# Empty tiles of a routed-expert stage placed behind short experts, with the two weight streams parted at an expert boundary

### Which function is being tuned?

```python
scores = sigmoid(x @ router_w.T)                   # 16 experts
_, topk_idx = top_k(scores + e_bias[None, :], 4)   # each token goes to 4 of them
topk_w = take_along_axis(scores, topk_idx, axis=1); topk_w /= topk_w.sum(-1)
...
gu = x @ gu_w.T                                    # per expert: 2048 -> 2 x 768
g, u = split(gu, 2, axis=1)
y = silu(g) * u @ d_w.T                            # 768 -> 2048
acc + c[:, None] * y                               # c: 0 where the expert isn't chosen
...
routed + shared                                    # one shared expert for all tokens
```

### What was edited?

Three things are changed. The positions at which experts begin (`cex`) are moved: an empty tile is put behind each expert of two tiles as long as empty tiles remain in its stream, one more behind the first expert of the second stream, and the second stream begins with expert 8 where both halves fit (24 and 23 tiles). The number of tiles stays 47. A tile's expert is then found from the experts' first tiles. And eight of the casts are issued during the output projection instead of at the end of the mixer.

```diff
-NPRE = NPRO + 62 * NPP
+NPRE = NPRO + 58 * NPP
...
                 for part in PRECAST[NPRO + (2 * (i - 1) + half) * NPP:
-                                    NPRO + (2 * i - 1 + half) * NPP]:
+                                    NPRO + (2 * i - 1 + half) * NPP] if i < 30 else []:
                     precast(gpsimd, din, wc, hand, part)
...
         load_w2(gpsimd, din, hand, 1)
+        for part in PRECAST[NPRE:NPRE + 4]:
+            precast(gpsimd, din, wc, hand, part)
         for og in range(2, 4):
             gpsimd.wait_ge(s_mm, 8 * (og - 1))
             load_w2(gpsimd, din, hand, og)
-        late = PRECAST[NPRE:]
-        for g in range(18, 30):
+            for part in PRECAST[NPRE + 4:NPRE + 8] if og == 2 else []:
+                precast(gpsimd, din, wc, hand, part)
+        late = PRECAST[NPRE + 8:]
+        for g in range(18, 18 + len(late) // 2):
             gpsimd.wait_ge(s_mm, g)
             for part in late[2 * (g - 18):2 * (g - 17)]:
                 precast(gpsimd, din, wc, hand, part)
-        for part in late[24:]:
-            precast(gpsimd, din, wc, hand, part)
...
+            Tm, N23, fit, T = cut[:, 0:1], cut[:, 1:2], cut[:, 2:3], cut[:, 3:4]
+            slackA, slackB, nA = cut[:, 4:5], cut[:, 5:6], cut[:, 6:7]
+            T8 = cex[:, 8:9]
...
+            s_v.up(vector.tensor_reduce(Tm, n16[:, :], axis=AX, op=ALU.max))
+            s_v.up(vector.tensor_scalar(two[:, :], c16[:, :], 2.0, None, op0=ALU.is_equal))
+            m = s_v.up(vector.tensor_scalar(N23, cin[:, 15:16], -23.0, None, op0=ALU.add))
...
+            s_v.up(vector.tensor_reduce(pre[:, :], g16[:, :, :], axis=AX, op=ALU.add))
...
+            s_v.up(vector.tensor_scalar(slackA, T, -1.0, 24.0, op0=ALU.mult, op1=ALU.add))
+            s_v.up(vector.tensor_tensor(slackB, T, N23, op=ALU.subtract))
...
+            m = s_v.up(vector.tensor_scalar(dA[:, :], pre[:, :], slackA, None, op0=ALU.min))
+            vector.wait_ge(s_v.h, m)
+            m = s_v.up(vector.scalar_tensor_tensor(pre[:, :], pre[:, :], nA, gtT[:, :],
+                                                   op0=ALU.subtract, op1=ALU.add))
+            vector.wait_ge(s_v.h, m)
+            m = s_v.up(vector.tensor_scalar(pre[:, :], pre[:, :], slackB, slackA,
+                                            op0=ALU.min, op1=ALU.add))
...
+            m = s_v.up(vector.scalar_tensor_tensor(cex[:, :], pre[:, :], fit, cex[:, :],
+                                                   op0=ALU.mult, op1=ALU.add))
+            vector.wait_ge(s_v.h, m)
+
             m = s_v.up(vector.tensor_tensor(
-                t16[:, :, :], _bc(cin[:, :], 1, 48),
+                t16[:, :, :], _bc(cex[:, :], 1, 48),
                 crt[:, 0:48].unsqueeze(2).to_broadcast([128, 48, 16]), op=ALU.is_le))
...
-            m = s_v.up(vector.tensor_scalar(tef[:, :], tef[:, :], 15.0, None, op0=ALU.min))
+            m = s_v.up(vector.tensor_scalar(tef[:, :], tef[:, :], 1.0, None, op0=ALU.subtract))
```

More of the change, by code:

```diff
@@ L1184, in experts @@
     cin = small("cin", [128, 16], F32, 64)
+    cut = small("cut", [128, 8], F32, 32)
+    two = small("two", [128, 16], F32, 64)
+    late = small("late", [128, 16], F32, 64)
+    gtT = small("gtT", [128, 16], F32, 64)
+    pre = small("pre", [128, 16], F32, 64)
+    dA = small("dA", [128, 16], F32, 64)
     posk = small("posk", [128, 4, 8], F32, 128)
@@ L1604, in order @@
             vector.wait_ge(s_v.h, m)
+            Tm, N23, fit, T = cut[:, 0:1], cut[:, 1:2], cut[:, 2:3], cut[:, 3:4]
+            slackA, slackB, nA = cut[:, 4:5], cut[:, 5:6], cut[:, 6:7]
+            T8 = cex[:, 8:9]
+            m = s_v.up(vector.scalar_tensor_tensor(n16[:, :], cex[:, :], 24.0, cex[:, :],
+                                                   op0=ALU.is_le, op1=ALU.mult))
+            vector.wait_ge(s_v.h, m)
+            s_v.up(vector.tensor_reduce(Tm, n16[:, :], axis=AX, op=ALU.max))
@@ new lines, in order @@
+            s_v.up(vector.tensor_scalar(two[:, :], c16[:, :], 2.0, None, op0=ALU.is_equal))
+            m = s_v.up(vector.tensor_scalar(N23, cin[:, 15:16], -23.0, None, op0=ALU.add))
+            vector.wait_ge(s_v.h, m)
+            s_v.up(vector.tensor_mul(g16[:, :, :], _bc(two[:, :], 1, 16), tri))
+            s_v.up(vector.tensor_tensor(fit, N23, T8, op=ALU.is_le))
+            m = s_v.up(vector.tensor_tensor(T, T8, Tm, op=ALU.subtract))
+            vector.wait_ge(s_v.h, m)
+            m = s_v.up(vector.scalar_tensor_tensor(fit, T8, 24.0, fit, op0=ALU.is_le, op1=ALU.mult))
@@ new lines, in order @@
+            vector.wait_ge(s_v.h, m)
+            s_v.up(vector.tensor_reduce(pre[:, :], g16[:, :, :], axis=AX, op=ALU.add))
+            m = s_v.up(vector.scalar_tensor_tensor(T, T, fit, Tm, op0=ALU.mult, op1=ALU.add))
+            vector.wait_ge(s_v.h, m)
+            s_v.up(vector.tensor_tensor(fit, N23, T, op=ALU.is_le))
+            s_v.up(vector.tensor_scalar(slackA, T, -1.0, 24.0, op0=ALU.mult, op1=ALU.add))
+            s_v.up(vector.tensor_tensor(slackB, T, N23, op=ALU.subtract))
+            s_v.up(vector.tensor_scalar(late[:, :], cex[:, :], T, None, op0=ALU.is_ge))
@@ new lines, in order @@
+            s_v.up(vector.tensor_scalar(gtT[:, :], cex[:, :], T, None, op0=ALU.is_gt))
+            m = s_v.up(vector.scalar_tensor_tensor(n16[:, :], cex[:, :], T, two[:, :],
+                                                   op0=ALU.is_lt, op1=ALU.mult))
+            vector.wait_ge(s_v.h, m)
+            s_v.up(vector.tensor_reduce(nA, n16[:, :], axis=AX, op=ALU.add))
+            m = s_v.up(vector.tensor_scalar(dA[:, :], pre[:, :], slackA, None, op0=ALU.min))
+            vector.wait_ge(s_v.h, m)
@@ new lines, in order @@
+            m = s_v.up(vector.scalar_tensor_tensor(pre[:, :], pre[:, :], nA, gtT[:, :],
+                                                   op0=ALU.subtract, op1=ALU.add))
+            vector.wait_ge(s_v.h, m)
+            m = s_v.up(vector.tensor_scalar(pre[:, :], pre[:, :], slackB, slackA,
+                                            op0=ALU.min, op1=ALU.add))
+            vector.wait_ge(s_v.h, m)
+            m = s_v.up(vector.tensor_tensor(pre[:, :], pre[:, :], dA[:, :], op=ALU.subtract))
+            vector.wait_ge(s_v.h, m)
@@ L1606, in order @@
+            m = s_v.up(vector.tensor_mul(pre[:, :], pre[:, :], late[:, :]))
+            vector.wait_ge(s_v.h, m)
+            m = s_v.up(vector.tensor_add(pre[:, :], pre[:, :], dA[:, :]))
+            vector.wait_ge(s_v.h, m)
+            m = s_v.up(vector.scalar_tensor_tensor(cex[:, :], pre[:, :], fit, cex[:, :],
+                                                   op0=ALU.mult, op1=ALU.add))
+            vector.wait_ge(s_v.h, m)
             m = s_v.up(vector.tensor_tensor(
-                t16[:, :, :], _bc(cin[:, :], 1, 48),
+                t16[:, :, :], _bc(cex[:, :], 1, 48),
```

### What does the profiler show before the change?

The page is one execution under the profiler, slowest core; times in us unless marked ns, Lnnn a source line. Parts: engine busy times, 40 slices in busy tenths (PEclk is TensorE's granted clock), DMA queues, the critical chain, the costliest instruction groups (busy, mean ns, idle before and its releaser), DMA issues.

```text
span 2610.5 us, 35564 instructions; the slowest of 8 cores (2555.5 to 2610.5 us)
## 1 busy us (share of the span) xinstructions
PE 2145.5 (82%) x11962; PEld 1022.6 (39%) x11962; DVE 1118.5 (43%) x1989; ACT 969.0 (37%) x1611; POOL 552.0 (21%) x557
## 2 busy tenths in 40 slices
PE   2769999999999996799879867594857594898897
PEld 1434444444444442344434423242323242344443
DVE  4568888887888885122443111020101020121121
ACT  2657777777777875000201212121201021222221
POOL 0101222222121211010011123241312241343241
PEclk9879999999999997899989979797978797999999
DMA  7699999999999999969777899979999979947726
GB/s 190 163 116 125 130 128 132 126 131 127 130 128 132 126 128 201 146 111 165 272 198 135 173 199 191 203 166 206 184 198 193 208 163 211 191 86 166 176 48 163
DMA packets 109728, 415.32 MB, mean 159 GB/s; under 512 B 34208, under 2 KB 50976, under 8 KB 91616
## 3 DMA queue, kind: packets, MB, share of 16 engines
q0 software_dynamic: 91136, 347.79, 79.7%
q1 hardware_dynamic: 18416, 65.25, 8.0%
HBM read 1015.83 MB, written 155.78 MB: 449 GB/s over the span
## 4 chain that ended last, share of the span: by engine, by line
PE 49%; DMA 33%; another core or an unknown queue 6%; DVE 3%; issue 3%; ACT 2%; SPq 1%; POOL 1%; DVEq 0%; ACTq 0%; POOLq 0%
PE pq L427 15%; DMA PD<-wdn,g_wrb 12%; PE pq L1370 12%; DMA wt<-w1p 11%; PE pS L1433 5%; PE pY L1433 4%; PE pS L1079 4%; PE pq L1079 4%; DMA PG<-wc,g_wrb 4%; DMA out<-yb,idxS 2%; DMA PD<-wc 1%; DMA PG<-wgb,g_wrb 1%; DMA xf<-xin 1%; PE pT L1395 1%
## 5 line engine op out<-in xcount | busy, mean ns | idle before, releaser
L427 PE MATMUL pq<-xln,wt 128*128 128x512 bf16 x3184 | 723.4, 381 | 16.9 <-DMA wt<-w1p 13.2
L1370 PE MATMUL pq<-PG,xTm 128*128 128x512 bf16 x2256 | 548.0, 392 | 92.6 <-DMA PG<-wgb,g_wrb 66.6
L427 PEld LDWEIGHTS pq<-xln,wt 128*128 128x128 bf16 x3184 | 300.9, 98 | 366.5 <-issue 42.4
L1433 PE MATMUL pS<-PD,hTm 128*128 128x512 bf16 x660 | 218.6, 416 | 182.5 <-DMA PD<-wdn,g_wrb 173.8
L1370 PEld LDWEIGHTS pq<-PG,xTm 128*128 128x128 bf16 x2256 | 218.0, 100 | 334.4 <-issue 125.1
L1529 DVE COPY hTm<-pT 128x256 bf16<-128x256 bf16 x165 | 48.1, 292 | 668.3 <-PE pT L1381 652.6
L816 DVE SCALAR_TENSOR_TENSOR acc<-raw,cw,acc 128x1024 f32<-128x1024 bf16 x192 | 303.2, 1579 | 21.8 <-ACT acc L639 8.1
L375 POOL TENSOR_TENSOR accq<-accq,g 128x1024 f32<-128x1024 f32 x32 | 100.2, 3131 | 653.8 <-PE pq L427 552.5
L1433 PE MATMUL pY<-PD,hTm 128*128 128x512 bf16 x660 | 215.1, 410 | 0.0
L1513 ACT ACTIVATE yb<-pS,wsel 128x1024 f32<-128x1024 f32 x47 | 52.4, 1115 | 416.8 <-PE pS L1433 387.1
L1489 ACT ACTIVATE xTm<-pT 128x512 bf16<-128x512 bf16 x188 | 112.2, 597 | 248.1 <-PE pT L1395 210.3
(11 more groups left out here) (217 smaller groups left out, 2467.8 us busy)
## 6 DMA issues: line engine op xcount, KB each, us to landing
wc<-wga POOLq DMA_DIRECT2D x128, 512.0 KB, 44.8
wt<-w1p POOLq DMA_DIRECT2D x66, 512.0 KB, 37.1
xf<-xin SPq DMA_DIRECT2D x16, 1024.0 KB, 5.6
wc<-wsx POOLq DMA_DIRECT2D x18, 512.0 KB, 48.4
g_xln2f<-w2t POOLq DMA_DIRECT2D x8, 1024.0 KB, 36.3
xres<-xin SPq DMA_DIRECT2D x32, 256.0 KB, 7.3
w2b<-w2t POOLq DMA_DIRECT2D x8, 1024.0 KB, 26.3
out<-x2sb SPq DMA_DIRECT2D x8, 1024.0 KB, 8.2
```

The lines of the kernel that those rows point to most:

```text
L427: mm = tensor.matmul(pq[q % 2][0:m, 0:b - a], w[:, kc, 0:m], xln[:, kc, a:b], start=(kc == 0), stop=(kc == KC - 1))
L1370: mm = tensor.matmul(pgu[(3 * i + j) % 2][:, :], src[:, kc, :], PG[P][:, j, 512 * kc:512 * kc + 512], start=(kc == 0), stop=(kc == KC - 1))
L1433: mm = tensor.matmul(pd[db // 2][:, (db % 2) * 512:(db % 2) * 512 + 512], hT[i % 2][:, kc, :], PD[P][:, kc, db * 512:db * 512 + 512], star ...
```

### What were the times without the change?

| | us |
|---|---|
| median of 3 runs (2626.27 to 2756.33) | 2630.55 |
| the profiled execution's own time | 2612.05 |
| its span, slowest core (core 1) | 2610.5 |
| spans of the eight cores | 2555.5 to 2610.5 |
| TensorE busy | 2145.5 (82%) |
| VectorE busy | 1118.5 (43%) |
| ScalarE busy | 969.0 (37%) |
| mean DMA rate | 159 GB/s |

### What happened to the run time?

The edit saved 3.8% of the run time.

| | before | after |
|---|---|---|
| median of 6 runs, us | 2630.19 | 2534.48 |
| lowest | 2624.57 | 2519.24 |
| ratio of after to before | | 0.9617 (95% interval 0.9581 to 0.9653) |
| profiled execution's own time | 2612.05 | 2519.24 |
| its slowest core's span | 2610.5 (core 1) | 2517.7 (core 6) |

The change is faster by 3.8%, 96 us between the medians, 92.8 us between the two spans.

The account below looks back on a forecast made before the run. TensorE in the expert stage was taken to be held up by weight waits: 43 tiles x 16.8 plus 14 changes x 12 make 890 us against 1044, a gain of about 150, so 2485 us, range 2425 to 2560.

Parts of the forecast that it names:

- Loads that no longer meet: Experts stage: moved empty tiles make the two streams load new experts in turn, one load per three tiles; gain about 150 us.
- The rival: Experts stage: waits come from DMA throughput, so 14 changes keep 24.8 us each, about 2655 us; no chance of its own.
- The cost of one change: Experts stage: each stream's change to a new expert was taken to cost 12 us, against 24.8 us in the dense stretch.
- The sum: Experts stage: 43 tiles x 16.8 us plus 14 changes x 12 us make 890 us, against 1044 us before.
- The cheap end of the kernel before: Experts stage after 2300 us: three changes were read as 8 us each, with loads standing alone and DMA 0.61 busy.
- The remaining pairs: Experts stage: the second stream's last experts stay unpadded, so their loads collide once or twice, within the 12 us per change.
- The casts: End of the mixer: moving eight casts out of it was called worth a few us either way.
- The added chain on VectorE: VectorE: the added small operations run under the shared expert's tiles, long before the first routed tile's wait; no cost given.

### Why the prediction came out as it did

The forecast was 2485 us, faster; measured were 2534 us, faster, inside the range of 2425 to 2560, with a gain of 96 us where 145 had been forecast.

**The main cause of the outcome.** The experts' weight loads meet less often and stand beside empty tiles: the 43 routed tiles between the fourth issue of down weights and the last took 969.6 us on the mean core instead of 1024.1, 968.6 instead of 1043.8 on the slowest, with the same 14 loads in them. The rest comes from casts that no longer stand ahead of the output projection's weights. With the casts alone moved the kernel took 0.988 of before, with the empty tiles alone moved 0.9779, with both 0.9617.

**Loads that no longer meet, right, but not the whole.** The gain was put down to weight loads that no longer meet. The number of loads is not it: with the streams parted at an expert but no tile padded, one load fewer than before, the kernel took 0.9941 of before, and moving the casts alone had given 0.988. Nor is DMA's mean throughput: with the same loads and the streams in phase, so that all meet, it took 0.9902; with none meeting 0.943 (part of one expert's tokens left out); the change as it is 0.9617. A load alone costs TensorE about 15 us after the change, a pair (two loads in neighbouring turns, one of each stream) 47, and the change takes the pairs from 4 or 5 per core to 2 or 3, and the loads behind the first two from 15 to 14 on the slowest core. At these prices, 1.9 pairs fewer on the mean core make 1.9 x (46.6 - 2 x 14.6) = 33 of its 54.5 us. The rest, some 22 us, is that each load became cheaper: a single one in the dense stretch (the slots up to about 2300 us) cost 20.6 us before and 14.5 after, a pair 50.2 and 46.6. On two cores with seven pairs each in both cases, padding alone took 35 us off the 43 tiles.

**The rival, wrong.** It held that each change of expert would keep its 24.8 us because DMA's rate sets it, and 2655 us. In the first 580 us of the new order DMA was 0.85 to 0.92 busy, as in the dense stretch before, and a load cost 15 us there. A high DMA share had not meant that DMA bounded the stage. In one place the rival's mechanism is there: while two loads met, the DMA engines were busy about all of 91 us at some 220 GB/s, and the second load ended 46.6 us after the first with 16.8 us of work between. DMA's rate bounds the burst, and not the stage.

**The cost of one change, mis-sized.** The sum took 12 us for each of 14 changes, colliding ones included. Measured on the slowest core: (968.6 - 43 x 16.8) / 14 = 17.6 us. The 43 tiles gained 75 us where 154 were forecast, and 14 x 5.6 = 79 us is that gap. Two things stood behind the 12. The cheap end of the kernel before was read as 24 us over three changes, 8 each, while the third of those had its wait in the tile behind the 14 counted; over the two inside it was 12. And that end was no model: loads there stood among empty tiles, with DMA 0.56 busy, against 14.6 us for a load alone in the new order. The remaining pairs, forecast as one or two, were two or three, near 47 us each: on the slowest core the ten single loads cost 15.2 us each and the two pairs 94 us together, so 45 of the 79 us are the single price and 34 the pairs.

**The casts, wrong.** They were called worth a few us either way. On every core TensorE had waited 23 to 27 us for the last quarter of the output projection's first weights, right behind those casts in the same queue; with the casts moved the wait is gone. Alone that made 31 us on one chip (2588 to 2557), a third of the whole gain. In the profiled execution of the change only 12 us of it reached the experts on the mean of the cores. VectorE on three cores then waited 26 to 31 us in sum for residual rows between 1150 and 1300 us (0 to 11 before), but that is not the whole reason: those cores gained 4 to 12 us, and the one that gained least, 2 us, waited hardly longer than before. On the chip where the casts were moved alone these waits were at most 12 us. Why the gain differs was not tried.

**Luck in the number.** With the empty tiles alone moved the ratio was 0.9779, which of 2630 us makes 2572 (2550 to 2594 by its interval), above the range's upper end of 2560 us. That the whole change came to lie inside it is owed to the casts, which had been priced at a few us.

**The added chain on VectorE, nearly right.** It was said to run under the shared expert's tiles. It takes 5.6 us, and TensorE's longest wait for VectorE there grew from 3.8 to 7.2 us: some 3 us, once.

**Slowest core and mean.** Before, each core had its own pattern, and the 43 tiles took 1010 to 1044 us; the sum was built on the worst. After, the pattern is much the same on all, 962 to 977 us. The mean core gained 54.5 us there, the slowest 75.

### What carries over to other kernels?

Where two streams of work share one transfer queue, look for transfers that fall together before calling the queue a bound: list the tiles by duration and count neighbours. Free slots are worth most between the bursts, and both the offset and the padding count: here padding with the streams in phase brought nothing beyond the casts (0.9902 against 0.988), as it came with seven pairs, and the offset of one tile took it to 0.9617. A mean DMA share says little about either; look at what DMA does while two transfers meet. A price read from a quiet stretch should be counted over the events that truly lie in it, and taken as a lower bound for a busy one.

### What did the runs show of the hardware?

A transfer waits behind a larger one in the same queue, and an engine that waits for it issues nothing else. GpSimd's scatter, issued at 2067.07 us behind a load of weights, had landed only at 2116 us; GpSimd stood for 32.8 us and issued the next weights 1.3 us apart behind it. Of two loads that met, the second ended 46.6 us after the first, with the DMA share at 1.02 and 0.98 and 219 and 224 GB/s over the two. This was seen in the trace; taking it away was not tried.

TensorE's granted clock is lower where such waits are frequent. In the dense stretch before the granted clock was 0.85 on the mean, in the end of loads standing apart 0.95; after the change 0.91 where loads are alone and 0.86 where they meet. The clock has only the two levels of 1.2 and 2.4 GHz, so a mean between them is a mix. The slow part lies behind waits for weights: in the pair of loads looked at, six matmuls right behind a wait of 8.25 us took 2.72 us, and eight behind one of 0.95 us took 1.89 us. The Trainium skill ("TensorE: Matmul & The Clock Gate", section "HAM oscillation — how this bites in real kernels") tells of waits for DMA that put the clock down so that the next tile starts cold; by that rule, the trace agrees.
